# Six steps of TensorE's order in an attention kernel: the weighting placed next to the scores

## The edit

In steps 0, 4, 6, 10 and 12 of a batch the P word becomes the first of its line, so it runs directly behind the `scores` of its step. In step 13 it becomes the last, directly in front of the `scores` of step 14. The lists of ScalarE and VectorE, the other lines and the ring of banks stay as they are. The words of a line other than P keep their order among themselves.

```diff
 PE_ORDER = (
-    "V30 P6- K30",
+    "P6- V30 K30",
     "K31 K21 P7-",
     "W0-",
     "W1- V11",
-    "V21 P0 V31",
+    "P0 V21 V31",
     "K41 K40 K61 X00+",
-    "V02 P1 K50 X10+",
+    "P1 V02 K50 X10+",
     "Q4 X20+ V12 X30+ Q5 K51",
     "K60 V32 X01+",
     "P2 Q6 V22 Q7",
-    "X11+ P3 K71 V33",
+    "P3 X11+ K71 V33",
     "F0 V03 K00+ K70",
-    "X21+ P4 V23 K10+ X31+",
-    "V13 V00+ Q2+ P5 Q1+",
+    "P4 X21+ V23 K10+ X31+",
+    "V13 V00+ Q2+ Q1+ P5",
     "K11+ V20+ Q0+ V10+ F1 K01+",
     "K20+ Q3+ V01+ F2",)
```

## What the kernel has to compute

```python
x = layer_norm(x, w, b)                                   # 750 context rows
lat = layer_norm(latents, ln2_w, ln2_b)                   # 224 rows
lat = lat * (1.0 + scale[:, None, :]) + shift[:, None, :]
q = einsum('bld,ed->ble', lat, Wq)
k, v = split(einsum('bld,ed->ble', concatenate((x, lat), axis=-2), Wkv), 2)
logits = einsum('bhqd,bhkd->bhqk', q * attn_scale, k * attn_scale)
w = softmax(logits)
out = einsum('bhqk,bhkd->bhqd', w, v)
return einsum('ble,de->bld', out, Wo)
```

## The kernel as it stood

| what | value |
|---|---|
| time, median of 3 | 1491.59 us (1490.13 to 1496.63) |
| the profiled execution: its own time, its span | 1496.37 us, 1494.6 us |
| TensorE matmul busy | 1358.9 us (91%) |
| VectorE busy | 1174.0 us (79%) |
| ScalarE busy | 1020.0 us (68%) |

### Profiler output for the unedited kernel

One profiled execution on the slowest core, in us unless ns is written; L12 is line 12 of the kernel. 1 busy time (PEld: TensorE's weight loads), 2 busy tenths in 40 slices (PEclk: granted clock), 3 DMA queues, 4 the chain that ended last, 5 costly groups with the idle time before them and its releaser, 6 DMA issues. The chain is left out here.

```text
span 1494.6 us, 28851 instructions
## 1 busy us (share of the span) xinstructions
PE 1358.9 (91%) x11489; PEld 921.9 (62%) x11489; DVE 1174.0 (79%) x1929; ACT 1020.0 (68%) x1592; POOL 73.0 (5%) x238
## 2 busy tenths in 40 slices
PE   3496999999999999999999999999999999759877
PEld 2464677667766676667666766676667667535443
DVE  7746788878887888878887888888887788748778
ACT  2537786787677767776678667866787667626770
POOL 0000000100000000000000001000000000000025
PEclk9698999999999999999999999999999999879999
DMA  7015467766675666667666657676666496754222
GB/s 279 8 54 84 93 115 150 133 119 110 143 136 119 113 145 123 120 114 163 110 132 114 154 107 122 115 162 106 125 119 116 92 190 119 124 134 160 57 67 74
DMA packets 493856, 180.13 MB, mean 121 GB/s; under 512 B 468988, under 2 KB 471852, under 8 KB 492700
## 3 DMA queue, kind: packets, MB, share of 16 engines
q1 hardware_dynamic: 493724, 178.29, 58.9%
HBM read 46.92 MB, written 13.89 MB: 41 GB/s over the span
## 5 line engine op out<-in xcount | busy, mean ns | idle before, releaser
L815 ACT ACTIVATE p_parts<-probs,linv 112x974 f16<-112x974 f32 x240 | 260.2, 1104 | 102.9 <-DMA p_t<-p_parts 84.7
L961 DVE TENSOR_REDUCE mx<-sc 112x2 f32<-112x1948 f32 x128 | 279.5, 2184 | 53.5 <-PE sc L736 50.2
L972 DVE SCALAR_TENSOR_TENSOR p_parts<-probs,linv,p_parts 112x974 f16<-112x974 f32 x240 | 285.9, 1228 | 20.9 <-ACT p_parts L815 20.2
L806 ACT ACTIVATE probs<-sc,nbias,scales 112x974 f32<-112x974 f32 x240 | 276.7, 1160 | 34.6 <-DVE p_parts L972 27.7
L666 PE MATMUL pj<-wkv_hi,xt_hi 128*128 128x256 f16 x1024 | 279.9, 273 | 0.0
L667 PE MATMUL pj<-wkv_lo,xt_hi 128*128 128x256 f16 x1024 | 279.5, 273 | 0.0
L668 PE MATMUL pj<-wkv_hi,xt_lo 128*128 128x256 f16 x1024 | 279.4, 273 | 0.0
L666 PE MATMUL pj<-xt_hi,wkv_hi 128*128 128x487 f16 x512 | 190.8, 373 | 0.8 <-DVE xt_lo L937 0.4
L667 PE MATMUL pj<-xt_lo,wkv_hi 128*128 128x487 f16 x512 | 190.5, 372 | 0.0
L668 PE MATMUL pj<-xt_hi,wkv_lo 128*128 128x487 f16 x512 | 189.6, 370 | 0.0
L751 PE MATMUL ob<-p_t,v_hi 128*64 128x224 f16 x2048 | 161.1, 262 | 4.7 <-issue 3.6
(11 more groups left out here) (193 smaller groups left out, 2231.5 us busy)
## 6 DMA issues: line engine op xcount, KB each, us to landing
rows<-in_ctx SPq DMA_DIRECT2D x8, 1280.0 KB
kv_raw<-in_L_xcond_Wkv SPq DMA_DIRECT2D x4, 1024.0 KB, 9.1
p_t<-p_parts SPq DMA_TRANSPOSE x240, 4.7
rows<-in_x SPq DMA_DIRECT2D x8, 448.0 KB
x_res<-in_x SPq DMA_DIRECT2D x8, 448.0 KB, 3.9
x_scratch<-x_res SPq DMA_DIRECT2D x8, 448.0 KB, 4.3
xn_scratch<-x_res SPq DMA_DIRECT2D x8, 448.0 KB, 4.2
rows<-xn_scratch SPq DMA_DIRECT2D x8, 448.0 KB, 6.7
```

The costliest lines, as they stand in the source:

```text
L806: nc.scalar.activation(probs_of(ts)[0:QT, a, :].rearrange("q (n k) -> q n k", n=2), sc[0:QT, a, :, 0:KH], ACT.Exp, bias=nbias[0:QT, a:a + ...
L815: nc.scalar.activation(parts_of(ts)[0:QT, a, 0, 0:KEYS], probs_of(ts)[0:QT, a, :], ACT.Copy, scale=linv[0:QT, a:a + 1]).then_inc(p_hi_done, 1)
L961: nc.vector.tensor_reduce(mx[0:QT], sc[0:QT, :, :, 0:KH], AX.XY, ALU.max).then_inc(mx_ready, 1)
L972: nc.vector.scalar_tensor_tensor(parts_of(ts)[0:QT, a, 1, 0:KEYS], probs_of(ts)[0:QT, a, :], linv[0:QT, a:a + 1], parts_of(ts)[0:QT, a, 0, ...
```

## A guess before measuring

TensorE was taken as the limit in the attention. About 1.8 us lost per batch, 14 us in all, less 4.3 us gained, gave 10 us more; with some wait perhaps absorbed, 1500 us was expected, range 1486 to 1511 us.

## On the chip

Change in run time: +1.2%.

The changed kernel takes 1510.55 us (median of 4 runs, 1508.34 to 1515.8), against 1493.19 us (median of 4, 1490.13 to 1496.63) for the kernel before: ratio 1.012, 95% interval 1.0089 to 1.0151. It is 17.4 us slower; by the interval the loss lies between 13 and 23 us. The profiled execution has a span of 1509.8 us against 1494.6 us.

The account below looks back on a forecast made before the run.

Parts of the forecast that it names:

- Boundaries: TensorE going from projection to weighting matmuls: one boundary less per weighting, about 0.09 us each, 4.3 us gained in all.
- Step 12: Attention, step 12: X21 and what follows shift by up to 2.4 us, X31 wants its bank; 0.5 to 1.0 us lost.
- Step 13: Attention, step 13: Q1 needs the bank of V13, freed by VectorE at about 847.5; at least 0.8 us lost.
- In most of the six steps ScalarE and VectorE have slack.: Six changed steps: all but steps 12 and 13 can take a projection coming 2.4 us later.
- Some of the wait may be absorbed in later steps.: Steps after the bank waits: part of the loss may vanish, so 1500 us was expected; no separate size given.
- The forecast of 10 us for the eight batches: Whole attention: 14 us lost less 4.3 us gained gives 10 us more after rounding.

## Looking back

### Why the prediction was right about the way and short on the size

The main cause of the 17.4 us is that in three of the six steps TensorE has to wait for another engine, which the moved order has made late or caught late, and that this comes again in every batch.

- Step 12 is 1.25 us longer. The weighting delays the transposes X21 by 2.4 us. In ScalarE's list they stand in front of the high part of the probabilities and of the exponentials, so the exponentials begin 2.43 us later. They had 1.16 us of slack, and the next scores wait for the rest. TensorE waits 0.80 us for the bank of X21 as well, but that wait ends earlier.
- Step 13 is 1.00 us longer. Without the weighting in front, Q1 waits 0.93 us for the PSUM bank of V13. With this one line of the order changed alone, the kernel took 1502.42 us against 1495.95, and the step was longer by the same 1.00 us.
- Step 4 is 0.41 us longer, also by late exponentials.

From the first scores of the attention to the last, the whole change took 19.7 us more than before; 8.8 us of them lie in step 12, 7.0 in step 13 and 4.9 in step 4 (of which 1.65 us are a fall of the clock in one batch). With the lines of steps 12 and 13 put back, the kernel took 1.0014 times the time of before instead of 1.012 times.

**Boundaries, forecast as 0.09 us gained in each of the six steps, 4.3 us in all.** Right per step. One boundary less made steps 0, 6 and 10 shorter by 0.11 us in most batches, step 4 by 0.11 us once its wait was taken away and step 12 by 0.10 us once its split had been moved. In the whole change the gains of steps 4, 12 and 13 lie inside larger losses, so that only 1.6 us of the 4.3 are seen. (Four of the 48 places counted have nothing to pass: step 0 of the first batch and steps 10, 12 and 13 of the last.) The Trainium skill, TensorEngine Tiling (Array Packing), section Key Properties, says that a change of tiling mode drains the engine. The trace agrees with its direction: the first start after a change of shape comes 0.09 us later than within a run of equal shapes (0.20 against 0.11 us).

**Step 12, forecast as 0.5 to 1.0 us lost; it was 1.25.** The delay was forecast rightly, its price was taken from the wrong wait. The release of X21's bank was forecast 2.4 us late, at 838.9 us of the old trace. It came 10.26 us after the start of the step's scores (849.51 - 839.25), which on the old trace (828.77) is 839.03. TensorE was ready for X31 at about 838.1, not 838.4, so that it waited 1.0 us and not 0.5; with one boundary less that alone would be about 0.9 us. But the exponentials, which stand behind the same split, let the next scores start 0.4 us later still (0.89 us from X31 to the scores, 0.49 before). The prediction named them in the chain and gave them no price. Their slack could have been read from the kernel before: 1.40 us from their end (837.31) to the next scores (838.71), where 0.24 us is the least that the runs show. With the split of X21 placed behind the high part of the probabilities in ScalarE's list, and the weighting still in front, step 12 went from 11.20 to 9.89 us.

**Step 13, forecast as 0.8 us lost "at least, more with VectorE late from step 12".** The wait is there, and it is the one forecast, but step 12 adds nothing to it. TensorE waits 1.1 us longer than it would between two matmuls, and the step is 1.0 us longer with the boundary taken off. With step 13 alone changed it was 12.55 us as well. Counted from the start of the step's scores, VectorE comes to V13 at the same time in both traces, after 8.13 us (846.84 - 838.71 before, 858.59 - 850.46 after). The 0.8 us was too small since it was counted from the moment at which ScalarE began to split Q2 (846.69). TensorE had started the weighting, its next word, at 846.59, and could have begun Q1 at about 846.5.

**"In most of the six steps ScalarE and VectorE have slack."** This is the step of the prediction that failed. It put the loss of step 4 at nothing, and no row was read for it; step 4 cost 0.41 us in every batch but the first, where it cost 2.06 with the fall of the clock. ScalarE's list has the split of V21 in front of the exponentials of step 4. The exponentials had 1.53 us of slack and began 1.95 us later, since ScalarE sat idle for V21 (2.28 us in the kernel with steps 12 and 13 put back), and the scores of step 5 waited 0.45 us. Moving only this split behind the exponentials, with steps 12 and 13 put back, brought step 4 from 9.66 to 9.14 us. It is the same omission as in step 12: what ScalarE had to spare in front of the next scores was not priced.

**"Some of the wait may be absorbed in later steps."** It was not. With step 13 alone changed, steps 14, 15 and the ones behind them are as long as before, and TensorE is late by 1.0 us in each of seven batches. In the kernel before, batch 4, TensorE has no wait from step 12 to step 15. The waits that it has further on (0.95 us at the end of step 2, 1.51 us in step 7, 0.50 us in step 8) stayed as long as they were: what TensorE waits for there comes late by the same amount.

The forecast of 10 us for the eight batches against the 19.7 us measured from first to last scores, step by step with the boundaries taken off: steps 12 and 13 together 13.0 forecast, 15.7 measured; step 4 a gain of 0.7 forecast, a loss of 4.9 measured; steps 0, 6 and 10 a gain of 2.2 forecast, 1.6 measured. So over half of the shortfall is step 4. The remaining 0.6 us are a few single batches, such as 0.59 us in step 3 of batch 5. Step 10 of batch 2 is longer in all four kernels with its weighting in front (by 0.45 us, and 0.28 to 0.38 in the others). There the high part of the probabilities, which ScalarE does ahead of X11 and of the exponentials, waited 2.57 us for the DMA that turns the probabilities (0.54 us before, in the same batch). With step 13 alone changed it waited 1.95 us and step 10 kept its length; why the DMA is late in this batch stays open.

Outside the attention the profiled execution after is 4.4 us shorter than the one before, 1.4 us ahead of the first scores and 3.0 us behind the last, in code that the change doesn't touch. That is why the spans differ by about 15 us only. In the six traces the stretch ahead of the first scores takes 105.6 to 108.2 us and the one behind the last 187.5 to 191.8 us, with no pattern by what was changed; no run explains it.

### What to carry to other kernels

When an engine's order is changed, follow what is passed, not only what is moved: each instruction that now comes later has a place in the list of another engine, and everything behind that place is late too. Where two waits follow from one delay, price both: the one that ends last sets the time. Two of the three losses here were not in the order of TensorE but in the lists that had been laid out for the old one; moving one word in ScalarE's list took each of them away. For a ring of buffers, compare the release of a bank with the moment at which the engine could issue its next word, which is its last start plus one pitch, and not with the moment at which a reader sees the last result. A gain of 0.1 us a step is smaller than almost any wait that the move can wake.

### What the runs showed of the hardware that was not expected

A change between the three shapes of matmul (128 rows by 128 columns, 64 by 112, 128 by 64) costs about the same in each direction, 0.09 to 0.1 us, whichever pair it is: projection to weighting puts 0.20 us between starts that are otherwise 0.11 us apart, weighting to projection or to transposes 0.19 us where they are otherwise 0.10, and scores to projection, scores to weighting and (behind 487 columns) projection to scores 0.30 us where they are otherwise 0.21.

In batch 0, ahead of step 4, TensorE is idle for 2.1 to 3.1 us in the six traces, since its scores wait for exponentials. In the kernel after, the idle time was 3.12 us, and 1.4 us behind its end the granted clock fell to the lower of its two levels (1.2 instead of 2.4 GHz) just as the weighting began. The view is of stretches of TensorE's time: stretch, length, busy time (count), granted clock as a share of full speed, share of DMA, GB/s. First the weighting behind the scores in the kernel after, then the projection that stands there in the kernel before, which had been idle for 2.92 us:

```profile
140.17:143.50 3.33, 3.33 (x38) 0.50 0.60 113
```

```profile
141.60:144.20 2.60, 2.60 (x26) 1.00 0.78 144
```

The weighting took 4.07 us instead of 2.4, and step 4 of this batch was 2.06 us longer instead of 0.41. It fell also with the split of X21 moved (there from the scores on, after 2.11 us of idle time, and the step was 2.04 us longer), but not with steps 12 and 13 put back, where the same weighting followed the same scores after an idle time of 2.55 us. So the length of the idle time alone doesn't decide it (2.11 us with a fall, 2.92 us without), it is no fixed part of the order, and 1.65 of the 19.7 us lie in it. What decides it is not shown.
